# A transformer layer on one core: GpSimd splits the first pair's two key projections in later steps, and adds the output bias in pieces

## The edit

In the first pair GpSimd splits the halves of the queries where it did, and the halves of the keys later: `k0` in step (1, 1) and not in (1, 0), `k1` in step (1, 3) and not in (1, 1). The bias was added to one batch's eight tiles by one instruction, for the first batch after step (1, 5) and for the second after (1, 7) of the first pair. It is now added by four instructions of two tiles each, after steps (1, 2) to (1, 5): the first batch's in the first pair, the second batch's in the fourth.

```diff
+        FIRST_SPLITS = {(0, 6): (0, 6), (0, 7): (0, 7), (1, 1): (1, 0), (1, 3): (1, 1)}
...
-            def add_bias(b):
-
-                pool.wait_ge(xhat_done, NT * (b + 1))
-                pool.tensor_tensor(h_sb[:, b * NT:(b + 1) * NT, :], h_sb[:, b * NT:(b + 1) * NT, :],
-                                   b_sb[:, :].unsqueeze(1).broadcast_to([P, NT, D]), ALU.add).then_inc(bias_added, 1)
+            def add_bias(b, t):
+
+                tiles = slice(b * NT + 2 * (t - 2), b * NT + 2 * (t - 1))
+                if t == 2:
+                    pool.wait_ge(xhat_done, NT * (b + 1))
+                pool.tensor_tensor(h_sb[:, tiles, :], h_sb[:, tiles, :],
+                                   b_sb[:, :].unsqueeze(1).broadcast_to([P, 2, D]), ALU.add).then_inc(bias_added, 1)
...
             def divide(pair):
                 for k in range(2):
                     for t in range(SPH):
-                        split_qk(pair, k, t)
+                        if pair.i > 0:
+                            split_qk(pair, k, t)
+                        elif (k, t) in FIRST_SPLITS:
+                            split_qk(pair, *FIRST_SPLITS[k, t])
...
-                        if (k, t) == (1, 5) and pair.i == 0:
-                            pool.wait_ge(attn_loaded, 32)
-                            add_bias(0)
-                        if (k, t) == (1, 7) and pair.i == 0:
-                            add_bias(1)
+                        if k == 1 and 2 <= t < 6 and pair.i in (0, 3):
+                            if t == 2 and pair.i == 0:
+                                pool.wait_ge(attn_loaded, 32)
+                            add_bias(pair.i // 3, t)
...
                         if (k, t) == (1, 7) and pair.i in (0, 4):
-                            dve.wait_ge(bias_added, 1 + pair.i // 4)
+                            dve.wait_ge(bias_added, 4 * (1 + pair.i // 4))
```

## What the kernel has to compute

```python
# x: 2 x 1024 tokens, width 128, 8 heads of 64
h = token_embedding_and_convolution(x)                 # relu, 2 x 1024 x 128
a = layernorm(h)
q, k, v = split(a @ Wq.T)                              # spectral-normed weight
dots = einsum('bhid,bhjd->bhij', q, k) * exp(temperature)
dots = where(eye(n), -max, dots)
out = einsum('bhij,bhjd->bhid', softmax(dots), v)
h = h + out @ Wo.T + b_out                             # b_out: the output bias
h = h + mixture_of_experts(layernorm(h))
```

## Where the time went without the edit

| | |
|---|---|
| median of 3 executions | 493.3 us (493.2 to 495.34) |
| the profiled execution | 492.9 us, span 490.8 us |
| PE busy (TensorE matmul) | 470.6 us, 96% |
| PEld busy (weight load) | 403.8 us, 82% |
| DVE busy (VectorE) | 421.0 us, 86% |
| ACT busy (ScalarE) | 361.9 us, 74% |
| POOL busy (GpSimd) | 299.5 us, 61% |
| granted TensorE clock | full in every slice |

### Profiler output for the unedited kernel

How to read it: one execution, slowest core, us unless ns; L and a number is a source line. 1 busy time by engine, 2 the same in 40 slices (tenths; PEclk the granted TensorE clock), 3 DMA queues, 4 the chain that set the end, 5 groups by cost and what they waited for, 6 DMA issues and landing times.

```text
span 490.8 us, 11385 instructions
## 1 busy us (share of the span) xinstructions
PE 470.6 (96%) x3840; PEld 403.8 (82%) x3840; DVE 421.0 (86%) x708; ACT 361.9 (74%) x686; POOL 299.5 (61%) x357
## 2 busy tenths in 40 slices
PE   2989999999999999999999999999999999999797
PEld 2955788888988898888888898889888988889685
DVE  5469989988998898889998899889988999979655
ACT  1258888887888788887888788877887788683643
POOL 2114697888667866875468866886688556752000
PEclk9999999999999999999999999999999999999999
DMA  6500009631963196353523493339333933000002
GB/s 234 219 1 0 2 11 211 135 87 27 201 126 85 25 200 132 85 116 68 110 64 87 88 202 66 87 82 203 69 85 77 201 76 85 1 2 2 3 14 76
DMA packets 29484, 44.78 MB, mean 91 GB/s; under 512 B 3200, under 2 KB 21120, under 8 KB 29184
## 3 DMA queue, kind: packets, MB, share of 16 engines
q1 hardware_dynamic: 28864, 44.21, 38.6%
q10 hardware_dynamic: 576, 0.00, 0.1%
HBM read 6.46 MB, written 1.05 MB: 15 GB/s over the span
## 4 chain that ended last, share of the span: by engine, by line
PE 89%; DVE 5%; ACT 2%; DMA 2%; issue 1%; POOL 0%; SPq 0%; DVEq 0%; ACTq 0%; POOLq 0%
PE ps L698 24%; PE ps L682 21%; PE ps L664 11%; PE ps L665 11%; PE ps L605 5%; PE ps L741 3%; PE ps L600 2%; PE ps L887 2%; DMA arena<-in_wqkv_rows 2%; PE ps L870 2%; DVE neg_max L1380 1%; DVE pt_lo L1364 1%; PE ps L901 1%; PE ps L575 1%; PE ps L563 1%
## 5 line engine op out<-in xcount | busy, mean ns | idle before, releaser
L1364 DVE TENSOR_TENSOR pt_lo<-ps,pt_hi 128x512 fp32r<-128x512 f32 x256 | 163.6, 681 | 1.6 <-ACT pt_hi L1041 1.6
L1380 DVE TENSOR_REDUCE neg_max<-ps 128x1 f32<-128x1024 f32 x128 | 156.6, 1223 | 9.0 <-PE ps L669 5.2
L1041 ACT ACTIVATE pt_hi<-ps 128x512 fp32r<-128x512 f32 x256 | 138.9, 596 | 31.6 <-PE ps L682 31.5
L440 POOL TENSOR_SCALAR probs<-probs,inv_sum 128x1024 f32<-128x1024 f32 x128 | 143.9, 1124 | 26.7 <-POOL inv_sum L437 26.7
L698 PE MATMUL ps<-pt_hi,v_slot 128*128 128x256 f32 x512 | 149.9, 324 | 0.0
L1061 ACT ACTIVATE probs<-ps,neg_max 128x1024 f32<-128x1024 f32 x128 | 142.4, 1113 | 4.5 <-DVE neg_max L1380 2.3
L682 PE MATMUL ps<-ident,probs 128*128 128x128 f32 x1024 | 133.0, 273 | 1.1 <-DVE pt_lo L1364 0.5
L682 PEld LDWEIGHTS ps<-ident,probs 128*128 128x128 f32 x1024 | 117.0, 140 | 15.0 <-DVE v_all L1284 0.7
L698 PE MATMUL ps<-pt_lo,v_slot 128*128 128x256 f32 x512 | 127.7, 282 | 0.0
L437 POOL TENSOR_TENSOR inv_sum<-row_sum,powers 128x1 f32<-128x1 f32 x128 | 70.4, 550 | 82.3 <-ACT probs L1061 82.3
L698 PEld LDWEIGHTS ps<-pt_hi,v_slot 128*128 128x128 f32 x512 | 96.8, 189 | 9.7 <-issue 9.7
(11 more groups left out here) (145 smaller groups left out, 395.2 us busy)
## 6 DMA issues: line engine op xcount, KB each, us to landing
q_st<-arena SPq DMA_DIRECT2D x28, 256.0 KB, 3.7
k_hi<-arena SPq DMA_DIRECT2D x28, 256.0 KB, 5.1
k_lo<-arena SPq DMA_DIRECT2D x28, 256.0 KB, 5.2
v_slot<-v_all SPq DMA_DIRECT2D x14, 512.0 KB, 3.9
arena<-arena SPq DMA_DIRECT2D x28, 256.0 KB, 4.9
f_sb<-in_f SPq DMA_DIRECT2D x2, 1024.0 KB, 10.3
x<-in_tok SPq DMA_DIRECT2D x2, 512.0 KB, 7.6
w_slot<-in_w_pairs SPq DMA_DIRECT2D x8, 128.0 KB, 2.0
```

Source lines behind the costliest of these rows:

```text
L440: pool.tensor_scalar(probs[:, t % 4, :], probs[:, t % 4, :], inv_sum[:, t % 4:t % 4 + 1], 1.0, ALU.mult, ALU.mult).then_inc(norm_done, 1)
L1041: act.activation(dst, ps[:, transposes_bank(t, a, drain), :].rearrange("p (j c) -> p j c", c=P), ACT.Copy).then_inc(hi_done, 1)
L1364: dve.tensor_tensor(pt_lo[at], ps[:, transposes_bank(t, a, drain), :].rearrange("p (j c) -> p j c", c=P), pt_hi[at].bitcast(F32), ALU.subt ...
L1380: dve.tensor_reduce(neg_max[:, t % 4:t % 4 + 1], ps[:, SCORES + 2 * (t % 2):SCORES + 2 * (t % 2) + 2, :].rearrange("p a c -> p (a c)"), AX ...
```

## Expected

TensorE was taken to set the pace, with the key transfer as the path to watch. A 5.0 us delay less 2.7 us slack gave 2.3 us, plus 0.2 us for ScalarE: +2.5 us, so 495.8 us, range 494.3 to 497.5.

## Measured

Run time stayed within half a per cent, up by 0.47%.

| | before | after |
|---|---|---|
| median | 493.2 us (492.13 to 495.39, 15 executions) | 495.18 us (494.52 to 497.39, 15 executions) |
| ratio, 95% interval | | 1.0047 (1.0035 to 1.0059) |
| span of the profiled execution | 490.8 us | 494.0 us |
| PE busy | 470.6 us | 471.8 us |
| POOL busy | 299.5 us | 301.4 us |

The kernel became slower. The medians differ by 1.98 us (0.40%); the ratio estimated from all executions is 1.0047, which is 2.3 us. The two profiled executions lie 3.1 us apart (492.9 and 495.98 us), more than the medians, as that of the changed kernel lies above its median. No engine was busy for more than 2 us longer than before; TensorE waits in places where it did not.

A forecast was written before the change was run, and what follows sets the result against it.

The forecast's parts named there:

- TensorE sets the pace: From 80 us through the second pair, TensorE was said to have practically no gap and so to set the pace.
- GpSimd's time is free until somebody waits for what it makes: Where the change acts, GpSimd's own time costs nothing unless its probabilities or the second pair's split keys are waited for.
- a slack of 2.7 us: Before the change, the first head's last keys land at 83.2 us and the second pair's scores need them at 85.92.
- the end of the split at 77.4 us: GpSimd's last key split, behind the second head's third step, was to end near 77.4 us, 5.0 us later.
- the whole train shift with the split: Transfers fill the DMA engines in a row, so all shift by 5.0 us and the last piece lands near 88.2 us.
- this costs 2.3 us at the second pair's first scores: TensorE was to wait 5.0 - 2.7 = 2.3 us for the last keys there.
- the loss would not be made good: After its wait for the keys TensorE is full, so it cannot win back the 2.3 us.
- the 0.2 us for a short wait of ScalarE: The next transfer train also shifts and may make ScalarE wait at the second pair's first projection; 0.2 us added.
- nothing but the keys would change anybody's wait: The earlier probabilities and the 2.40 us bias additions made nobody wait, so removing them takes nothing off the path.
- one short gap before, 0.54 us at 77.7 us: TensorE's gap before the change, put down to VectorE and counted among what is not on the path.
- The strongest way to the other side: Later transfers run more densely, the split ends earlier, and slack absorbs nearly all: 493.5 us; within 0.5% was given 0.46.

## Looking back

### Why the prediction was right, and which of its terms were off

The time was forecast as 495.8 us (494.3 to 497.5) and is 495.18 us; slower was forecast and the kernel is slower, by 2.0 us in the medians where 2.5 were expected. Of the outcomes it weighed, the one given most, 0.51, was a loss of more than half a percent; the measured 0.47% lies just inside half a percent, which was given 0.46. The main cause was the one named, and a second one was missed.

**The main cause is the keys that land after the scores that need them.** GpSimd splits the second pair's keys, and the SyncE queue then moves them in a train of six transfers, two of queries and four of keys, for which TensorE's first scores of the second pair wait. The last split ends at 77.8 us where it ended at 72.4; the train's last transfer is issued 5.4 us later and lands at 88.68 us, and TensorE starts the second pair's scores at 88.81 us where it started them at 85.92. With the late splits alone the kernel took 494.86 us (ratio 1.0042, 1.003 to 1.0055), with both the splits and the bias pieces 495.18 us. With everything as changed except that the two query transfers left before the last split, it took 493.81 us (ratio 1.0011, 0.9996 to 1.0027), and TensorE had no wait for the keys.

**Step by step.** The prediction said that TensorE sets the pace and that GpSimd's time is free until somebody waits for what it makes. Of what GpSimd makes, only the keys became such a wait. It said that the keys had a slack of 2.7 us (landed at 83.2 us, needed at 85.92). That held: with the splits late but the last of them one step earlier, and the bias as before, it ended at 73.9 us, 1.5 us later than before, and the kernel took 492.82 us (ratio 0.9999, 0.9981 to 1.0017). It put the end of the split at 77.4 us, and it was 77.8; the difference is a start 0.4 us later of the whole attention in that execution. It let the whole train shift with the split, and it did, by 5.4 us for 5.4 us (both 5.0 us, as forecast, when counted from the first pair's first scores).

It forecast that this costs 2.3 us at the second pair's first scores. Counted from the first pair's first scores, to take out the later start, they came 2.48 us later than before. Of that only 1.56 us are idle time for the keys, since TensorE had come to them late, for the reason given below; with the splits alone it was 1.85 us idle and 1.62 us later. The prediction also said that the loss would not be made good, and it was not: from the second pair's first scores to the end it took 404.88 us before and 405.19 us after.

**A term of the sum that the runs do not bear out** is the 0.2 us for a short wait of ScalarE at the second pair's first projection. The wait is there, 0.82 us for the last transfer of the next train:

```profile
100.66 0.69 ACT L989 ACTIVATE arena<-ps,norm_sb 128x512 f32<-128x512 f32 x1 [0.82 <-DMA k_lo<-arena]
```

But TensorE had no idle row from 92 to 112 us, so the wait was not handed on. With the splits alone ScalarE waited 0.51 us there, and from the second pair's first scores to the end it took 404.76 us, not longer than before.

**The step that failed** is that nothing but the keys would change anybody's wait. TensorE had one short gap before, 0.54 us at 77.7 us, and the prediction left it out of the sum because it belonged to VectorE. It did belong to VectorE, but VectorE's time there depends on what GpSimd does beside it. Normalising two tiles took 0.59 us where GpSimd was idle and 1.76 us where it was normalising probabilities and adding a bias piece, and TensorE then waited 0.89 us for VectorE. With the bias pieces alone, no key late, the kernel took 493.8 us (ratio 1.002, 1.0006 to 1.0034).

The sizes agree from run to run. Three of VectorE's pairs of normalisations stand where it has no gap behind them (71 to 80.5 us). Together they took 3.14 us before, 3.65 with the bias pieces alone, and 3.90 in the changed kernel with the queries moved early: 0.51 and 0.76 us more. TensorE's path from the first pair's to the second pair's first scores grew by 0.53 and 0.77 us. With the splits alone and the last one a step earlier they took 3.14 us again, and the path was as long as before (55.30 and 55.31 us).

The Trainium skill, "SBUF — State Buffer", section "SBUF: two separate sides", says that VectorE in a two-port mode and GpSimd take a shared pair of ports by an exclusive lock, for a whole instruction. The trace agrees where VectorE's two instructions ended 0.08 us after GpSimd's two, and in the 36 of 56 in all traces that were lengthened and ended 0.07 to 0.09 us after one of GpSimd's. The traces do not show in which mode VectorE's instructions ran, and GpSimd's reciprocal of one column did not lengthen them. That the lock is what held them was not tested apart.

**Why VectorE's loss hardly showed in the changed kernel.** The two losses lie one behind the other on TensorE, and the later one is a wait for a fixed moment. The keys land near 88.7 us whatever TensorE does before; if it comes 0.8 us later, it waits 0.8 us less. Where the keys' wait was removed, 0.77 us was left; where it is there, the path to the second pair's first scores is set by the keys alone. It grew by 1.62 us with the splits alone and by 2.48 us with both changes. Most of that difference of 0.86 us comes from the bias pieces in another way: one of them, 0.73 us long, stands ahead of the last split, which ended 0.69 us later than with the splits alone, counted from the first scores. This is read from the two traces; no run isolates it. In the medians the two are closer, 494.86 and 495.18 us.

**The strongest way to the other side** was that transfers begun later would run more densely, so that the slack takes up the delay. It did not come: the last transfer was 6.10 us from issue to landing where it had been 6.0.

### What to carry to other kernels

When an operation off the critical path is moved later, follow its product to the consumer that has a deadline, through the whole train of transfers behind it, and compare the delay with that product's slack. Here the slack was 2.7 us: a split 1.5 us later was free, and one 5.4 us later (5.0 when counted from the start of the attention) delayed TensorE by about what lay beyond the slack, 2.5 us. If a wait for a transfer cannot be avoided by an earlier product, take out of the train what does not depend on the late piece; moving two of six transfers ahead gave back about 1.4 us of 2. And an engine's idle time may be what lets its neighbour run at full speed, so moved work has to be read against VectorE's rows too.

### What the runs showed of the hardware that was not expected

- VectorE's normalisation of one 128x128 f32 tile in SBUF took 0.33 us at best and up to 1.18 us while GpSimd was working. In seven traces all 36 lengthened ones of 56 ended 0.07 to 0.09 us after a GpSimd cast, subtraction, normalisation or bias piece; beside GpSimd's 0.55 us reciprocal of one column they took 0.33 to 0.34 us.
- With the last split one step later still, TensorE waited 5.16 us for the keys. Its granted clock fell to half during the wait and stayed there for some 5 us of work, which cost 2.4 us more; with waits of 1.56 and 1.85 us the granted clock stayed at its full level. The loss is therefore not proportional to the delay: a split 2.3 us later took the kernel from 495.18 to 499.7 us.
- A wait of TensorE that the profile puts down to GpSimd (0.89 us) was one for VectorE. Its transposes wait for probabilities, which GpSimd had ready at 79.63 us, and for a bank that VectorE emptied at 82.15 us; TensorE went on at 82.29. The profile named a normalisation of the next step, which ended at 82.17 us and which these transposes do not need.
